# Identity made on GpSimd, seven zero matmuls behind attention, and two residual products in the waits of pair 15

## The diff under test

The identity is no longer an input. VectorE's memset of the tile of ones gets a semaphore, and GpSimd selects the diagonal of that tile into `ident`. Of the four residual products two stay in pair 0, and two go behind `output_head(14, 1)` and behind the two `attend_head` of pair 15. The first product of parts into `o_bank` (pair 0, head 0) is issued as two halves of 256 columns. `keep_clock(10)` becomes `keep_clock(7)`, and ScalarE rounds context piece 6 behind the copies of the transposed `x1`.

```diff
+            pool.wait_ge(ones_set, 1)
+            pool.affine_select(ident[:, :], ones[:, :], [[-1, P]], ALU.is_equal, 0.0, base=0, channel_multiplier=1)\
+                .then_inc(ident_set, 1)
...
-            act.dma_start(ident[:, :], ident_in).then_inc(ident_set, 16)
...
-            for j in range(3, ROW_PIECES):
+            for j in range(3, ROW_PIECES - 1):
                 high(("rows", j))
             for j in range(2):
                 act.wait_ge(x1t_mm, j + 1)
                 nc.scalar.copy(x1t[...], x1t_bank[j][:, 0:S]).then_inc(x1t_out, 1)
+            high(("rows", ROW_PIECES - 1))
...
-            nc.vector.memset(ones[:, :], 1.0)
+            nc.vector.memset(ones[:, :], 1.0).then_inc(ones_set, 1)
...
                     if c == 1:
-                        pe.wait_ge(ident_set, 16)
+                        pe.wait_ge(ident_set, 1)
                         residual(0)
-                    if c > 0:
-                        residual(c)
-                    if c == 1:
+                        residual(1)
                         keep_clock(2)
...
+                def o_cols(first_col, last_col):
+                    return three(o_bank[:, first_col:last_col], ...)
+                if p == 0 and h == 0:
+                    o_cols(0, D // 2)
+                    return o_cols(D // 2, D)
+                return o_cols(0, D)
...
             output_head(PAIRS - 2, 1).then_inc(o_mm, 1)
+            residual(2)
             pe.wait_ge(v_out, PAIRS)
             pe.wait_ge(pt_out, PAIRS)
             for h in range(2):
                 attend_head(PAIRS - 1, h, last_pv_bank[h][:, 0:P]).then_inc(pv_mm, 1)
+            residual(3)
             output_last()
-            keep_clock(10)
+            keep_clock(7)
```

More of the change, by code:

```diff
@@ L105, in settle, with build @@
         self.engine.wait_ge(self.semaphore, self.n)
-def build(nc, first_in, mask_in, w_stream, ctx_cols, ctx_rows, xa_bq, xa_bk, ffn_rows, ident_in, out):
+def build(nc, first_in, mask_in, w_stream, ctx_cols, ctx_rows, xa_bq, xa_bk, ffn_rows, out):
     ctx = ExitStack()
@@ L207, in build @@
         chunk_in = [sem(f"chunk_in{c}") for c in range(DC)]
-        ident_set = sem("ident_in")
+        ident_set = sem("ident_set")
+        ones_set = sem("ones_set")
         warm_set = sem("warm_set")
@@ L894, in transpose_q, with residual @@
                 nc.tensor.transpose(qk_bank[h][:, 0:P], q_rows[:, h * P:(h + 1) * P], ident[:, :]).then_inc(qk_mm, 1)
+            def residual(c):
+                nc.tensor.matmul(o_bank[:, c * P:(c + 1) * P], x_f4[:, c, P:2 * P], ident[:, :],
+                                 start=c == 0, stop=False)
             def first_pair():
                 q_raw, v_raw = (raw_of((m, 0)) for m in "qv")
-                def residual(c):
-                    nc.tensor.matmul(o_bank[:, c * P:(c + 1) * P], x_f4[:, c, P:2 * P], ident[:, :],
-                                     start=c == 0, stop=False)
                 for c in range(DC):
@@ L978, in output_head @@
                     pe.wait_ge(at_lo, p + 1)
-                return three(o_bank[:, :], lambda a, _: at[:, a, h * P:(h + 1) * P],
-                             lambda b, _: w_parts[b][:, slot, h * D:(h + 1) * D], [0], start=False, stop=False)
+                def o_cols(first_col, last_col):
+                    return three(o_bank[:, first_col:last_col], lambda a, _: at[:, a, h * P:(h + 1) * P],
+                                 lambda b, _: w_parts[b][:, slot, h * D + first_col:h * D + last_col], [0],
+                                 start=False, stop=False)
+                if p == 0 and h == 0:
+                    o_cols(0, D // 2)
+                    return o_cols(D // 2, D)
+                return o_cols(0, D)
             def output(p):
@@ L1163, in _ @@
                 ins.then_inc(dn_mm, 1)
-_ARGS = ["first_in", "mask_in", "w_stream", "ctx_cols", "ctx_rows", "xa_bq", "xa_bk", "ffn_rows", "ident_in"]
+_ARGS = ["first_in", "mask_in", "w_stream", "ctx_cols", "ctx_rows", "xa_bq", "xa_bk", "ffn_rows"]
 def kernel(x, ctx_4096, L0_attn_wq, L0_attn_wkv, L0_attn_wo, L0_xattn_Wq, L0_xattn_bq, L0_xattn_Wk, L0_xattn_bk,
@@ L1206 @@
         "ffn_rows": np.ascontiguousarray(np.broadcast_to(rows, (P, rows.size))),
-        "ident_in": np.eye(P, dtype=np.float32),
     }
```

## The program it belongs to

```
scores = einsum('bqhd,bkhd->bhqk', q[..., :128], k) * 192**-0.5   # 32 heads, causal over blocks of 128 rows
attn   = einsum('bhqk,bkhd->bqhd', softmax(masked scores), v)
x = layernorm(x + attn.reshape(B, S, 4096) @ wo)
x = layernorm(x + cross_attention(x, ctx_4096, Wq, bq, Wk, bk))    # 1601 context rows
x = layernorm(x + quantised_swiglu_ffn(x))
```

## Where the time went without the edit

| what | before |
|---|---|
| median time, 3 runs | 233.05 us |
| profiled execution, its own time | 232.37 us |
| span of its slowest core (core 0) | 230.6 us |
| PE busy | 222.5 us, 97% |
| ACT busy, DVE busy | 142.6 us (62%), 164.9 us (72%) |
| PE's share of the chain that ended last | 91% |
| ScalarE's casts to `w_hi`: idle before them for a DMA | 3.0 us, of it 3.00 ahead of the first one at 12.02 us |
| granted TensorE clock, 0 to 222 us | 1.00 in each stretch read |
| DMA share, 15 to 25 us | 0.99 at 342 GB/s |
| landing of the loaded identity | 3.1 us after its issue at 0.74 us |

### Its profile

One profiled execution on the slowest core, in us unless ns is written; L12 is line 12 of the kernel. 1 busy time (PEld: TensorE's weight loads), 2 busy tenths in 40 slices (PEclk: granted clock), 3 DMA queues, 4 the chain that ended last, 5 costly groups with the idle time before them and its releaser, 6 DMA issues.

```text
span 230.6 us, 4307 instructions; the slowest of 8 cores (229.6 to 230.6 us)
## 1 busy us (share of the span) xinstructions
PE 222.5 (97%) x1659; PEld 204.9 (89%) x1659; DVE 164.9 (72%) x346; ACT 142.6 (62%) x267; POOL 19.0 (8%) x16
## 2 busy tenths in 40 slices
PE   7999999999999999999999999999999999999980
PEld 2899999999999999999999999999998699888550
DVE  2169897877859595959577584949495587778854
ACT  3179697776667585858667676758585703563410
POOL 0000000122140404040000000000000100000300
PEclk9999999999999999999999999999999999999998
DMA  6999999959697979997798858485845253000001
GB/s 147 291 311 355 331 340 327 264 161 271 209 284 217 283 222 251 319 325 211 261 256 228 239 179 245 138 265 117 256 145 176 91 181 95 1 3 1 0 0 46
DMA packets 13700, 46.36 MB, mean 201 GB/s; under 512 B 1776, under 2 KB 2416, under 8 KB 13552
## 3 DMA queue, kind: packets, MB, share of 16 engines
q1 hardware_dynamic: 13392, 45.89, 66.2%
q10 hardware_dynamic: 288, 0.20, 0.3%
HBM read 45.82 MB, written 0.26 MB: 200 GB/s over the span
## 4 chain that ended last, share of the span: by engine, by line
PE 91%; issue 5%; POOL 1%; DVE 1%; ACT 1%; POOLq 0%; ACTq 0%
PE bank L855 68%; PE bank L863 8%; PE bank L869 3%; PE bank L1052 3%; PE bank L957 3%; PE bank L907 2%; PE bank L894 2%; PE bank L1082 1%; PE bank L994 1%; POOL raw L393 1%; PE bank L901 0%; POOLq L110 0%; POOL small L383 0%; ACT raw L537 0%; ACT raw L552 0%
## 5 line engine op out<-in xcount | busy, mean ns | idle before, releaser
L573 DVE TENSOR_TENSOR w_lo<-raw,w_hi 128x1024 fp32r<-128x1024 f32 (+1 forms) x69 | 82.5, 1214 | 5.8 <-ACT w_hi L402 4.3
L855 PE MATMUL bank<-w_hi,xt 128*128 128x256 f32 (+1 forms) x408 | 80.4, 288 | 0.0
L402 ACT CAST w_hi<-raw 128x1024 fp32r<-128x1024 f32 (+1 forms) x69 | 70.6, 1053 | 3.0 <-DMA raw<-w_stream 3.0
L855 PEld LDWEIGHTS bank<-w_hi,xt 128*128 128x128 f32 x408 | 65.2, 189 | 0.5
L855 PE MATMUL bank<-w_lo,xt 128*128 128x256 f32 (+1 forms) x204 | 57.8, 283 | 0.0
L855 PE MATMUL bank<-xt,w_hi 128*128 128x256 f32 x240 | 44.7, 285 | 0.0
L855 PEld LDWEIGHTS bank<-xt,w_hi 128*128 128x128 f32 x240 | 37.6, 188 | 1.3
L855 PEld LDWEIGHTS bank<-w_lo,xt 128*128 128x128 f32 x204 | 38.5, 189 | 0.2
L855 PE MATMUL bank<-xt,w_lo 128*128 128x256 f32 x120 | 33.7, 281 | 0.0
L602 DVE TENSOR_TENSOR at<-bank,at 128x256 fp32r<-128x256 f32 x15 | 6.4, 425 | 34.9 <-ACT at L429 34.9
L408 ACT ACTIVATE prob<-bank,small 128x256 f32<-128x256 f32 x32 | 14.9, 471 | 13.6 <-DVE small L583 13.6
(11 more groups left out here) (139 smaller groups left out, 276.8 us busy)
## 6 DMA issues: line engine op xcount, KB each, us to landing
raw<-w_stream SPq DMA_DIRECT2D x70, 512.0 KB, 6.8
raw<-ctx_cols SPq DMA_DIRECT2D x6, 512.0 KB, 7.5
raw<-ctx_rows SPq DMA_DIRECT2D x6, 512.0 KB, 6.1
rows<-ffn_rows SPq DMA_DIRECT2D x1, 1152.0 KB, 9.8
first<-first_in SPq DMA_DIRECT2D x4, 256.0 KB, 4.1
raw<-ctx_rows SPq DMA_DIRECT2D x1, 256.0 KB, 3.9
raw<-ctx_cols SPq DMA_DIRECT2D x1, 132.0 KB, 8.1
mask<-mask_in SPq DMA_DIRECT2D x1, 128.0 KB, 11.5
```

What stands on the lines that cost most here:

```text
L402: nc.scalar.copy(parts(k)[0], raw_of(k)).then_inc(hi_done["act"], 1)
L573: nc.vector.tensor_tensor(lo, raw_of(k), hi.bitcast(F32), ALU.subtract).then_inc(lo_done["dve"], 1)
L855: ins = nc.tensor.matmul(out_, lhs(a, st), rhs(b, st), start=start and k == 0, stop=stop and k == n - 1)
```

## Expected

The prediction took TensorE, busy 97% of the span, to bound the kernel before and after. Its terms, 0.37 + 0.4 - 0.1, gave about 0.7 us off 233.05: 232.4 us expected, between 231.6 and 233.2.

## On the chip

New time over old: 0.9965, so close to no change.

The changed kernel took 232.56 us, the kernel before 233.31 us (medians of 20 runs each), 0.75 us less. The ratio is 0.9965, 95% interval 0.995 to 0.9981, which is 0.82 us with 0.44 to 1.17 us around it. One run of each kernel took 261.7 us, that of the changed kernel with one die at a granted clock of 0.82, and the ratio leaves both out as slow runs. The profiled execution's slowest core (core 5) spans 230.0 us instead of 230.6 us.

A forecast was written before the change was run, and what follows sets the result against it.

The forecast's parts named there:

- Behind attention: Between attention and cross-attention: three fewer zero products free TensorE 0.65 us earlier; counted as 0.4 us gained.
- ScalarE's casts moved behind the copies: Behind attention: with the last cast, about 0.5 us, moved later, ScalarE's casts end at 182.6 instead of 183.11, freeing the copy.
- Pair 15: Last pair of attention: two residual products, 0.22 us each, fall into TensorE pauses of 0.47 and 0.16 us; charged 0.1 us.
- The head: In pair 0: two residual products, 0.22 us each, leave TensorE's chain; counted as 0.3 to 0.44 us gained.
- The identity: At the kernel's start: its load was ready long before first use, so making it elsewhere is worth nothing by itself.
- The clock: At the hand-over to cross-attention: fewer zeros drop the granted clock, products run slower, giving 235 us; slower by over 0.5% 0.06.

## Looking back

### Why the prediction was nearly right, and which terms were off

The time and the size came out as forecast: 232.56 us against the predicted 232.4 us, and a ratio of 0.9965 (0.995 to 0.9981), where "a third of a per cent" was said. The main cause is the cut from ten to seven products of zeros, which TensorE runs behind attention while it waits for `x1`: on every one of the eight cores the stretch from VectorE's batch statistics of `o_bank` to the first product of cross-attention fell from 2.85 to 2.49 us, 0.36 us. It did so too when only the edits behind attention were made, and between two kernels that differ in nothing but these ten or seven products. The second part is the head, about 0.25 us. The two make 0.6 us; what is measured beyond that, 0.82 us with 0.44 to 1.17 us around it, no run assigns, so that the closeness of the forecast is in part luck.

- **Behind attention (predicted 0.4 us): right, 0.36 us.** The seven zero products end just before the centred `x1` is there. Of the 0.65 us that three products take, 0.07 us go to the wait of the matmul stream for VectorE, and 0.22 us to the first two transposes, which take 0.45 us on the chain behind the pause and took 0.23 us right behind the zeros. From there VectorE's chain over the statistics sets the pace. By these rows a further cut of zeros would bring nothing; no run tried it.
- **ScalarE's casts moved behind the copies (predicted to be needed to leave the copy free): wrong, worth nothing.** With the old order put back into the changed kernel (one run) the stretch stayed at 2.49 or 2.50 us on all cores: on core 5 the four casts end at 183.04 us and the copy starts at 183.09 us, because the transposes' results come no earlier.
- **Pair 15, the last pair of heads (charged 0.1 us for the two residual products, of x with the identity, that were moved into its pauses): mis-sized, 0.** From the first weight load of the last attention products to the first of the last output product it took 1.13 us before and after, and over the whole of attention the mean stretch was 158.17 us before and 158.11 us after. The first product, of 0.22 us, fits what the matmuls' starts leave: 0.46 us lie between the starts of the last output product and the first attention product (177.86 and 178.32 us, core 0 before), where one such output product starts 0.23 us behind another. Why the second one cost nothing either, where the weight loads had stood idle 0.16 us only, the rows do not show.
- **The head (predicted 0.3 to 0.44 us of two residual products taken out): the step that was mis-sized.** The stream did get 0.44 us shorter (4.77 to 4.33 us up to the first product with a weight piece). But I took TensorE, 97% busy and without idle time in front of the products of parts on the profile's page of one core, for the bound of this stretch on all cores, and asked of ScalarE only whether its first cast would move. The weight pieces after the first land at a time of their own: on core 5 of the changed kernel TensorE waited 0.65 us for the low part of a piece that landed at 13.9 us, and at 20.11 us it was where the slowest core of the earlier kernel was at 20.12 us. With the edits of the head and of pair 15 alone the cores' spans fell by 0.25 us on the mean (231.66 to 231.41 us, each with a standard error of 0.08). With the two zero products between the products of pair 0 taken out, or eight more put in, TensorE's stream differs by 2.13 us, and the spans of the cores at full clock differed by 1.21 us (standard error 0.17). Somewhat over half of what is done to TensorE's stream here reaches the end. The error was hidden in the sum, as the 0.1 us charged in pair 15 was not due and the whole change's interval (0.44 to 1.17 us) holds both sums.
- **The identity (predicted worth nothing by itself): right.** With only the identity made on GpSimd instead of loaded, the ratio was 0.9987 (0.9957 to 1.0017) and the mean span of the cores the same 231.66 us. ScalarE's casts of x began earlier by 0.8 and 0.3 us on the mean of the cores, but TensorE first uses them at 13.7 us or later.
- **The clock (the way to a slower time): it did not fall.** The windows of core 5 after, with PE busy, PEclk, DMA share and GB/s as columns:

```profile
181.00:183.00 2.00, 1.93 (x10) 1.00 0.06 23
183.00:186.00 3.00, 2.84 (x24) 1.00 0.06 4
```

The granted clock is 1.00 on both sides of the new pause, with TensorE busy 1.93 us of 2.00, and so it is on all eight cores from 178 to 222 us. The sixteen products behind the pause took 2.02 us before and after, so the engine stayed at the level of 2.4 GHz.

What stays open: how the head's part of the gain divides between the cores that set the measured time. The slowest core of each execution is what is timed, and the intervals of the single runs (0.7 per cent wide for the edits of the head and of pair 15) cannot place 0.25 us. That memory traffic sets the landing times is read from waits in the timelines; no run moved a landing by itself.

### What to carry to other kernels

A TensorE row without idle time on one core says what bounds that core in that execution; where the first loads of a kernel run at a DMA share near 1, look at every core for waits on them before you count a shortened stream in full. Zero products between two stages can be cut back until the engine waits for the data instead of for them, as long as the products behind keep their pace. Put small independent products into pauses that the trace shows, and judge what they cost by the stretch between the same two rows before and after, not by the gap between weight loads.

### What the runs showed of the hardware

**The cores do not start alike.** The same twelve zero products at the head took 5.30 us on some cores and 4.19 us on others, before and after alike: at first they start 0.43 us apart (loads at 1.64, 2.07, 2.49 us on core 5), which for 512 columns is the 1.2 GHz level, and later 0.21 us apart, the 2.4 GHz level, and the moment of the step differs from core to core. The granted clock in the windows reads 1.00 on both sides of this step (core 5 after, 1 to 3 us and 5 to 7 us), so the spacing of equal products shows it and the column does not. This moves the first product of x between 5.22 and 6.33 us, more than either end of the change is worth. The Trainium skill ("TensorE: Matmul & The Clock Gate", Part 1) says that the number of slow products at a kernel's start varies from run to run of the same kernel; these traces agree, with 4.19 to 5.30 us for the same products, and show it from core to core of one execution too.

**A middle clock on a part of the cores.** On one chip the granted clock of some cores was 0.81 in the head's second half. The windows of core 6 of the changed kernel with the old cast order:

```profile
10.00:13.00 3.00, 3.00 (x16) 1.00 1.01 309
13.00:16.00 3.00, 3.00 (x21) 0.87 1.01 329
16.00:19.00 3.00, 3.00 (x24) 0.81 0.98 318
19.00:23.00 4.00, 4.00 (x32) 0.81 1.03 342
23.00:40.00 17.00, 17.00 (x140) 0.98 0.98 325
```

Its stretch from the first product of x to the first transpose of probabilities took 17.15 us, without a wait, where core 6 of the changed kernel took 15.88 us at a granted clock of 1.00: 1.27 us more, over three times the gain behind attention. The same section of the Trainium skill describes a limiter that takes a die to 13/16 of the clock once three of its cores run dense matmuls; 0.81 is that share, and the trace agrees with the level. By that section the lower clock holds while the load lasts; here the measurement decides, and it differs: this core was back at 0.98 on the mean from 23 to 40 us with TensorE busy throughout, and the eight cores of the changed kernel, all busy with dense products, were at 1.00 from 23 to 222 us.
